# Counting adjacency rows in two steps instead of four, and the wide-row count without TensorE, in a graph attention layer

## The chip, the cores and the metric

The kernel runs on one core of one Trainium2 chip. The metric is the device time of one execution in microseconds (us), the median of several runs. Engines are named as the profile names them: PE (TensorE matmuls), PEld (its weight loads), DVE (VectorE), ACT (ScalarE), POOL (GpSimd) and SP (the queue that issues every transfer here).

## What is computed

For 32 graphs of 512 nodes with 1024 features (16 heads of 64):

```python
Wh = matmul(h, W)                          # 512x1024 by 1024x1024
e = leaky_relu(Wh1 + Wh2)                  # one number per node and head
att = softmax(where(adj == 0, NEG_INF, e)) # adj is 0 or 1
att = att * adj
y = elu(matmul(att, Wh))
x = layernorm(x + y)
```

Since `e` belongs to a node and a head and not to a pair of nodes, the softmax needs of each row of `adj` only how many of its entries are not zero. The second matmul then takes `adj` itself as its weights, and its rows are scaled afterwards.

## The kernel before

The graphs are handled one after the other ("batches", 32 of them). A batch has T = 4 steps of 128 rows each, and then an aggregation. In the code `n = T * b + t` numbers all steps.

**PE.** In step t it multiplies 128 rows of x by W in two halves h of 512 columns (`product`, L223). Numbers are split into a high and a low part, so each half is 8 rounds (k) of 3 matmuls and a step is 48 matmuls. The aggregation (`aggregate`, L249) is 8 groups g of 8 matmuls, in `HP_ORDER`; group g writes bank `g % 4` of `hp_ps`, so from g = 4 on it waits until DVE has emptied that bank (`z_ready`, L253). All four `Wh_low` tiles of a half must be ready for it (L256). Before round k = 2 of the second half of step 3, `count_wide` (L244) multiplies `wide_rows` by `ones` on PE; before the last round PE waits for that number in SBUF (L282), and after the step it reads it into a register and takes one of two branches (with or without `adjT_low`).

**DVE.** In step t of batch b, in this order (L503): `xT_low` for the next step (L389), `add_x` (L412) and `residual_sum` (L417) for tile t of the batch before, the cast of `adjT` to float (L394), the count of entries not zero of adj tile t (L405), `adjT_low` (L398), in step 3 `wide_row` (L517), then for each half `Wh_low` (L426) and `Wh_a` (L430), and `sum_heads` (L435). In step 3 the softmax of tiles 0 to 2 stands between the halves. After step 3 come the softmax of tile 3 and the eight `scale_rows` (L485) that empty the aggregation's banks.

**ACT.** In step t (L328): the exponential of z for tile t of the batch before (L305), `xT_high` for the next step (L301), `adjT_high` (L344), the sum of squares of adj tile t (`adj_sq`, L348), `normalise` (L314) of the tile before, and `Wh_high` (L354) of both halves with `square` (L309) between them. In step 3 it also copies the wide-row number from PSUM (L360) and takes the softmax exponentials (L320).

**POOL** works out bounds (`row_bounds`) and the inverse deviation (`inverse_std`). **SP** issues in each step the loads of `xT`, `x`, `adj` and `adjT` and the store of the step before, each behind the wait that frees its place.

The engines are ordered by semaphores alone; each engine runs its instructions in the order written.

Of the kernel before, what the change touches and what calls it, by code (L numbers as in the profile page):

```python
# [5 lines left out]
P = 128  # L6
BANK = 512
ALU = mybir.AluOpType
ACT = mybir.ActivationFunctionType
# [13 lines left out]
def gat_layer(nc, x, xT, adj, adjT, W, a, out):  # L23
# [7 lines left out]
    with ExitStack() as ctx:  # L31
# [27 lines left out]
        adj_sq_sum = sb("adj_sq_sum", [P, T])  # L59
        wide_row = sb("wide_row", [P, T])  # L60
        wide_rows = sb("wide_rows", [P, 1])
        wide_count = sb("wide_count", [1, 1], I32)
        ones = sb("ones", [P, 1])
        cnt = sb("cnt", [P, 2, T])
# [50 lines left out]
        bound_raw = sem("bound_raw")  # L115
        bound_ready = sem("bound_ready")
        wide_ready = sem("wide_ready")
        wide_summed = sem("wide_summed")
        wide_count_ready = sem("wide_count_ready")
        Wh_done = sem("Wh_done")  # L120
        Wh_high_ready = sem("Wh_high_ready")
# [4 lines left out]
        prob_ready = sem("prob_ready")  # L126
        hp_done = sem("hp_done")
        z_ready = sem("z_ready")
        exp_ready = sem("exp_ready")
        residual_ready = sem("residual_ready")  # L130
        y_ready = sem("y_ready")
# [25 lines left out]
        @block.sync  # L157
        def _(sp):
            ctx_engine[0] = sp

            def load_xT(n, q):
                sp.dma_start(xT_raw[:, q, :, :].rearrange("p k i -> p (k i)"), xT[n, :, :]).then_inc(xT_loaded[q], 16)

            def load_x(n, t):
                sp.dma_start(x_row[:, t, :], x[n, :, :]).then_inc(x_loaded[t], 16)

            def load_adj(n, t):
                sp.dma_start(adj_row[:, t, :].bitcast(I32), adj[n, :, :]).then_inc(adj_loaded[t], 16)

            def load_adjT(n, t):  # L170
                sp.dma_start(adjT_raw[:, t, :].bitcast(I32), adjT[n, :, :]).then_inc(adjT_loaded[t], 16)

            def store(n, t):
                sp.wait_ge(norm_ready, n + 1)
                sp.dma_start(out[n, :, :], z[:, t, :]).then_inc(out_stored[t], 16)

            load_xT(0, 0)
            sp.dma_start(W_place[0], W[0, :, :]).then_inc(W_loaded[0], 16)
            load_xT(1, 1)
            for k in range(1, T):  # L180
                sp.dma_start(W_place[k], W[k, :, :]).then_inc(W_loaded[k], 16)
            for k in range(T, K):
                sp.wait_ge(W_low_ready, k - T + 1)
                sp.dma_start(W_place[k - T], W[k, :, :]).then_inc(W_loaded[k - T], 16)
            sp.dma_start(e_buf[:].rearrange("p q d -> p (q d)"), a.to_broadcast([P, 2 * D])).then_inc(a_loaded, 16)
            for t in range(T):
                load_adj(t, t)
                load_adjT(t, t)
            for t in range(T):
                load_x(t, t)  # L190

            def batch(b, first, last):
                for t in range(T):
                    n = T * b + t
                    if t < T - 2 or not last:

                        sp.wait_ge(xT_low_ready, n + 1)
                        load_xT(n + 2, t % 2)
                    if not first:
                        sp.wait_ge(residual_ready, n - T + 1)  # L200
                        load_x(n, t)
                        if t > 0:
                            store(n - T - 1, t - 1)
                    if not last:
                        sp.wait_ge(cnt_ready, n + 1)
                        sp.wait_ge(adj_sq_ready, n + 1)
                        load_adj(n + T, t)
                        sp.wait_ge(adjT_low_ready, n + 1)
                        load_adjT(n + T, t)
                if not first:  # L210
                    store(T * b - 1, T - 1)

            over_batches(batch)
            for t in range(T):
                store(T * (B - 1) + t, t)
            for t in range(T):
                sp.wait_ge(out_stored[t], 16 * B)

        @block.tensor
        def _(pe):  # L220
# [20 lines left out]
                            if k == K - 1:  # L241
                                done.then_inc(Wh_done, 1)

            def count_wide(b):  # L244
                pe.wait_ge(wide_ready, b + 1)
                nc.tensor.matmul(hp_ps[0][0:1, 0:1], wide_rows[:], ones[:],
                                 start=True, stop=True).then_inc(wide_summed, 1)

            def aggregate(b, first, adj_parts):  # L249
                for g, (t, h) in enumerate(HP_ORDER):  # L250
                    cols = slice(h * BANK, (h + 1) * BANK)
# [15 lines left out]
            def batch(b, first, last):  # L267
                if first:
                    first_products()
                for t in range(2 if first else 0, T):  # L270
                    n = T * b + t
                    pe.wait_ge(xT_low_ready, n + 1)
                    for h in range(HALVES):

                        pe.wait_ge(Wh_a_ready, 2 * (n - 2) + h + 1)
                        for k in range(K):
                            if t == T - 1 and h == 1 and k == 2:
                                if not first:
                                    pe.wait_ge(z_ready, 8 * b)
                                count_wide(b)  # L280
                            if t == T - 1 and h == 1 and k == K - 1:
                                pe.wait_ge(wide_count_ready, b + 1)  # L282
                            done = product(t, k, h)
                        done.then_inc(Wh_done, 1)

                wide = pe.value_load(wide_count[0:1, 0:1], min_val=0, max_val=N)
                pe.wait_ge(adjT_low_ready, T * b + T)
                with pe.If(wide > 0):
                    aggregate(b, first, (adjT_high, adjT_low))
                with pe.Else():  # L290
                    aggregate(b, first, (adjT_high,))
# [4 lines left out]
        def _(act):  # L296
            ctx_engine[0] = act

            def split_xT(n, q, loads):
                act.wait_ge(xT_loaded[q], 16 * loads)  # L300
                nc.scalar.activation(xT_high[:, q, :, :], xT_raw[:, q, :, :], ACT.Copy).then_inc(xT_high_ready, 1)  # L301

            def exp_z(m, t, place=e_place):

                nc.scalar.activation(place[t], z[:, t, :], ACT.Exp).then_inc(exp_ready, 1)  # L305

            def square(m, t, place=e_place):
                act.wait_ge(mean_ready, m + 1)
# [19 lines left out]
            def batch(b, first, last):  # L328
                for t in range(T):
                    n = T * b + t  # L330
                    if not first:
                        act.wait_ge(z_ready, 8 * (b - 1) + HP_AFTER[t])
                        if t > 1:

                            act.wait_ge(sq_ready, n - T - 1)
                        exp_z(n - T, t)
                    if not (first and t == 0) and (t < T - 1 or not last):

                        act.wait_ge(Wh_done, 2 * n)
                        split_xT(n + 1, (t + 1) % 2, 2 * b + (t + 1) // 2 + 1)  # L340
                    act.wait_ge(adjT_float, n + 1)
                    if not first:
                        act.wait_ge(hp_done, 8 * b)
                    nc.scalar.activation(adjT_high[:, t, :], adjT_raw[:, t, :], ACT.Copy).then_inc(adjT_high_ready, 1)  # L344
                    act.wait_ge(adj_loaded[t], 16 * (b + 1))
                    if not first or t > 0:
                        act.wait_ge(adj_sq_ready, n)
                    nc.scalar.activation(adj_sq[:], adj_row[:, t, :].bitcast(I32), ACT.Square,  # L348
                                         accum_out=adj_sq_sum[:, t:t + 1]).then_inc(adj_sq_ready, 1)
                    if not first and t > 0:  # L350
                        normalise(n - T - 1, t - 1)
                    for h in range(HALVES):
# [3 lines left out]
                        if h == 0 and not first:  # L356
                            square(n - T, t)
                        if h == 0 and t == T - 1:
                            act.wait_ge(wide_summed, b + 1)
                            nc.scalar.activation(wide_count[:], hp_ps[0][0:1, 0:1], ACT.Copy)\  # L360
                                .then_inc(wide_count_ready, 1)
                            softmax_exp(b, 0)
                if not first:
                    normalise(T * b - 1, T - 1)
# [6 lines left out]
            act.wait_ge(sq_ready, m)  # L371
            for t in range(T):
                act.wait_ge(z_ready, 8 * b + HP_AFTER[t])
                exp_z(m + t, t, e_place_last)
                if t > 0:
                    square(m + t - 1, t - 1, e_place_last)
# [7 lines left out]
        def _(dve):  # L384
# [23 lines left out]
            def add_x(b, m, t, place=e_place):  # L408

                dve.wait_ge(exp_ready, m + 1)  # L410
                dve.wait_ge(x_loaded[t], 16 * (b + 1))
                nc.vector.scalar_tensor_tensor(place[t], place[t], 1.0, x_row[:, t, :],  # L412
                                               ALU.min, ALU.add).then_inc(residual_ready, 1)

            def residual_sum(m, t, place=e_place):
                dve.wait_ge(residual_ready, m + 1)
# [86 lines left out]
            def batch(b, first, last):  # L503
                for t in range(T):
# [5 lines left out]
                        add_x(b - 1, n - T, t)  # L510
                        residual_sum(n - T, t)
                    adjT_to_float(b, t)
                    count_neighbours(b, n, t, first and t == 0)
                    split_adjT(n, t)
                    if t == T - 1:
                        dve.wait_ge(adj_sq_ready, n + 1)
                        nc.vector.tensor_scalar(wide_row[:], adj_sq_sum[:], WIDE * WIDE, None, ALU.is_gt, ALU.add,  # L517
                                                accum_out=wide_rows[:]).then_inc(wide_ready, 1)
                    split_Wh(n, t, 0, first and t == 0)
                    if t == T - 1:  # L520
                        exponents(b, 0, first)
# [21 lines left out]
        def _(pool):  # L543
# [34 lines left out]
            def batch(b, first, last):  # L578
                for t in range(T):
                    n = T * b + t  # L580
                    row_bounds(n, t, first and t == 0)
                    if not first:
                        inverse_std(n - T, t)

# [33 lines left out]
```

## Time and profile before

| what | us |
|---|---|
| median of 3 runs (2009.01 to 2013.69) | 2010.07 |
| the profiled execution | 2004.73 |
| its span, first to last instruction | 2002.9 |
| PE busy | 1891.2 (94%) |
| DVE busy | 1480.4 (74%) |
| ACT busy | 855.0 (43%) |
| POOL busy | 305.2 (15%) |
| DMA, mean | 137 GB/s |

The span is shorter than the profiled execution by 1.8 us, which is start and end of the launch. Busy shares are means over the whole span; where an engine idles and what ends it stands in the view of waits, and the order of single instructions in the timeline, where each row gives the start, the duration, engine, line, operation and tiles, and in brackets the idle time before it with what ended it. PE starts a matmul before the one before it has ended, so the distance of two starts is what one costs.

### The profile page before, as it was taken

The numbers are of one execution on the slowest core, as the hardware profiler recorded it, in microseconds if no ns is written. First come the engines' busy times: TensorE is split into PE (matmuls) and PEld (weight loads), VectorE is DVE, ScalarE is ACT, GpSimd is POOL, SyncE is SP. The second block draws the span as 40 slices with busy tenths as digits, with TensorE's granted clock in tenths as the row PEclk, the third lists the DMA queues.
The fourth block names the chain that finished last, engine by engine and source line by source line (L and its number), as shares of the span: only waits on it lengthen the run. The fifth ranks groups of instructions, "written<-read, shape, count | busy, mean of one in ns | idle before, by whom it ended". The sixth has DMA issues, their size and how long they took to land.

```text
span 2002.9 us, 28614 instructions
## 1 busy us (share of the span) xinstructions
PE 1891.2 (94%) x8256; PEld 1551.2 (77%) x8256; DVE 1480.4 (74%) x2825; ACT 855.0 (43%) x1385; POOL 305.2 (15%) x1034
## 2 busy tenths in 40 slices
PE   7999999999999999999999999999999999999995
PEld 6877787777787777877778777778777787777784
DVE  5777777777777777777777777777777777777776
ACT  4334443344443444444444434443444443344434
POOL 0111111111111111111111111111111111111112
PEclk9999999999999999999999999999999999999998
DMA  7234433334333444334443334443344443334322
GB/s 283 90 133 137 147 135 127 126 136 168 126 126 125 141 153 147 121 128 139 136 160 125 127 122 147 157 136 118 127 152 136 147 136 126 126 136 168 126 95 85
DMA packets 93477, 273.99 MB, mean 137 GB/s; under 512 B 10384, under 2 KB 10384, under 8 KB 93328
## 3 DMA queue, kind: packets, MB, share of 16 engines
q1 hardware_dynamic: 93456, 273.72, 39.9%
q8 instruction: 12, 0.20, 0.0%
q14 instruction: 9, 0.07, 0.0%
HBM read 206.57 MB, written 67.11 MB: 137 GB/s over the span
## 4 chain that ended last, share of the span: by engine, by line
PE 50%; DVE 27%; ACT 14%; issue 8%; ACTq 1%; POOL 0%; DVEq 0%; DMA 0%; POOLq 0%
PE hp_ps L259 12%; PE hp_ps L261 12%; PE Wh_ps L228 9%; PE Wh_ps L230 9%; PE Wh_ps L229 9%; DVE z L417 6%; DVE xT_low L389 6%; DVE e_buf L412 5%; ACT Wh_high L354 4%; ACT z L314 4%; DVE Wh_low L426 3%; DVE Wh_a L430 3%; ACT e_buf L309 2%; ACT adj_sq L348 2%; DVE adjT_raw L394 2%
## 5 line engine op out<-in xcount | busy, mean ns | idle before, releaser
L228 PE MATMUL Wh_ps<-W_high,xT_high 128*128 128x512 f32 x2048 | 809.8, 395 | 11.4 <-DVE W_low L495 7.8
L229 PE MATMUL Wh_ps<-W_high,xT_low 128*128 128x512 f32 x2048 | 804.1, 393 | 0.0
L230 PE MATMUL Wh_ps<-W_low,xT_high 128*128 128x512 f32 x2048 | 803.9, 393 | 0.0
L228 PEld LDWEIGHTS Wh_ps<-W_high,xT_high 128*128 128x128 f32 x2048 | 389.6, 190 | 93.4 <-issue 7.8
L230 PEld LDWEIGHTS Wh_ps<-W_low,xT_high 128*128 128x128 f32 x2048 | 388.8, 190 | 82.1
L229 PEld LDWEIGHTS Wh_ps<-W_high,xT_low 128*128 128x128 f32 x2048 | 389.9, 190 | 80.3
L426 DVE TENSOR_TENSOR Wh_low<-Wh_ps,Wh_high 128x512 fp32r<-128x512 f32 x256 | 177.1, 692 | 304.8 <-ACT Wh_high L354 302.4
L344 ACT ACTIVATE adjT_high<-adjT_raw 128x512 fp32r<-128x512 f32 x128 | 80.9, 632 | 751.3 <-DVE adjT_raw L394 751.3
L261 PE MATMUL hp_ps<-Wh_low,adjT_high 128*128 128x512 f32 x1024 | 398.5, 389 | 1.9 <-issue 1.9
L259 PE MATMUL hp_ps<-Wh_high,adjT_high 128*128 128x512 f32 x1024 | 398.7, 389 | 0.0
L485 DVE TENSOR_TENSOR z<-hp_ps,att_scale 128x512 f32<-128x512 f32 x256 | 171.3, 689 | 134.9 <-PE hp_ps L261 129.2
L557 POOL TENSOR_TENSOR cnt<-nodes,cnt 128x1 f32<-128x1 f32 x128 | 24.7, 193 | 1399.3 <-DVE nonzero L405 1399.3
L259 PEld LDWEIGHTS hp_ps<-Wh_high,adjT_high 128*128 128x128 f32 x1024 | 192.2, 188 | 44.3 <-issue 3.3
L261 PEld LDWEIGHTS hp_ps<-Wh_low,adjT_high 128*128 128x128 f32 x1024 | 192.2, 188 | 39.3
L354 ACT ACTIVATE Wh_high<-Wh_ps 128x512 fp32r<-128x512 f32 x256 | 148.9, 582 | 132.0 <-PE Wh_ps L230 131.9
L430 DVE TENSOR_TENSOR Wh_a<-Wh_ps,a_sum 128x512 f32<-128x512 f32 x256 | 174.3, 681 | 0.0
L305 ACT ACTIVATE e_buf<-z 128x1024 f32<-128x1024 f32 x126 | 132.7, 1054 | 90.4 <-DVE z L485 90.4
L389 DVE TENSOR_TENSOR xT_low<-xT_raw,xT_high 128x1024 fp32r<-128x1024 f32 x128 | 155.6, 1215 | 5.6 <-ACT xT_high L301 5.6
L435 DVE TENSOR_REDUCE head_sum<-Wh_a 128x16 f32<-128x1024 f32 x128 | 156.2, 1220 | 4.4
L314 ACT ACTIVATE z<-z,shift,rstd 128x1024 f32<-128x1024 f32 x128 | 157.4, 1230 | 2.2 <-POOL shift L575 2.2
L417 DVE SCALAR_TENSOR_TENSOR z<-z,e_buf 128x1024 f32<-128x1024 f32 x126 | 154.4, 1225 | 4.3
L412 DVE SCALAR_TENSOR_TENSOR e_buf<-e_buf,x_row 128x1024 f32<-128x1024 f32 x126 | 153.6, 1219 | 0.0
(61 smaller groups left out, 1180.0 us busy)
## 6 DMA issues: line engine op xcount, KB each, us to landing
xT_raw<-in_xT SPq DMA_DIRECT2D x128, 512.0 KB, 4.5
x_row<-in_x SPq DMA_DIRECT2D x128, 512.0 KB, 3.3
out<-z SPq DMA_DIRECT2D x128, 512.0 KB, 2.9
adj_row<-in_adj SPq DMA_DIRECT2D x128, 256.0 KB, 3.2
adjT_raw<-in_adjT SPq DMA_DIRECT2D x128, 256.0 KB, 3.4
z<-in_W SPq DMA_DIRECT2D x8, 512.0 KB, 5.4
e_buf<-in_a SPq DMA_DIRECT2D x1, 1024.0 KB, 8.3
```

The lines of the kernel that those rows point to most:

```text
L228: nc.tensor.matmul(to, high, W_high[:, k, cols], start=(k == 0), stop=False)
L229: nc.tensor.matmul(to, low, W_high[:, k, cols], start=False, stop=False)
L230: return nc.tensor.matmul(to, high, W_low[:, k, cols], start=False, stop=(k == K - 1))
L259: nc.tensor.matmul(hp_ps[g % 4][:], weights, Wh_high[:, j, cols], start=(j == 0 and part is adjT_high), stop=False)
L261: done = nc.tensor.matmul(hp_ps[g % 4][:], weights, Wh_low[:, j, cols], start=False, stop=(j == T - 1 and part is adj_parts[-1]))
L314: nc.scalar.activation(z[:, t, :], z[:, t, :], ACT.Identity, bias=shift[:, t:t + 1], scale=rstd[:, t:t + 1]).then_inc(norm_ready, 1)
L354: nc.scalar.activation(Wh_high[:, t, h * BANK:(h + 1) * BANK], Wh_ps[t % 2][h][:], ACT.Copy).then_inc(Wh_high_ready, 1)
L389: nc.vector.tensor_tensor(xT_low[:, q, :, :], xT_raw[:, q, :, :], xT_high[:, q, :, :].bitcast(F32), ALU.subtract).then_inc(xT_low_ready, 1)
L412: nc.vector.scalar_tensor_tensor(place[t], place[t], 1.0, x_row[:, t, :], ALU.min, ALU.add).then_inc(residual_ready, 1)
L417: nc.vector.scalar_tensor_tensor(z[:, t, :], z[:, t, :], 0.0, place[t], ALU.max, ALU.add, accum_out=row_sum[:, t:t + 1]).then_inc(y_ready, 1)
L426: nc.vector.tensor_tensor(Wh_low[:, t, cols], Wh_ps[t % 2][h][:], Wh_high[:, t, cols].bitcast(F32), ALU.subtract).then_inc(Wh_low_ready, 1)
L430: nc.vector.tensor_tensor(Wh_a[:, cols], Wh_ps[t % 2][h][:], a_sum[:, cols], ALU.mult).then_inc(Wh_a_ready, 1)
```

## The change

The count of entries not zero and the sum of squares of the adj tiles move: tiles 0 and 1 in step 0, tiles 2 and 3 in step 1, none in steps 2 and 3 (DVE, ACT, POOL's `row_bounds`, and SP's loads of `adj`). `wide_row` moves from step 3 to step 1. Its 128 partial numbers are then brought into one partition by a transfer that SP issues at the start of step 2, and DVE takes their maximum in step 3; the matmul on PE, the wait before it and the copy on ACT go. On ACT, exp(z) becomes relu(-z) and then exp(-that), with the `xT_high` split between the two, so that DVE's minimum with 1 becomes an addition of -1.

```diff
@@ SP
+                    if t == 2:
+                        sp.wait_ge(wide_ready, b + 1)
+                        sp.dma_start(wide_flat[:], wide_rows[:]).then_inc(wide_moved, 16)
...
-                        sp.wait_ge(cnt_ready, n + 1)
-                        sp.wait_ge(adj_sq_ready, n + 1)
-                        load_adj(n + T, t)
+                        for u in range(2 * t, min(2 * t + 2, T)):
+                            sp.wait_ge(cnt_ready, T * b + u + 1)
+                            sp.wait_ge(adj_sq_ready, T * b + u + 1)
+                            load_adj(T * b + u + T, u)
@@ PE
-            def count_wide(b):
-                pe.wait_ge(wide_ready, b + 1)
-                nc.tensor.matmul(hp_ps[0][0:1, 0:1], wide_rows[:], ones[:],
-                                 start=True, stop=True).then_inc(wide_summed, 1)
...
-                            if t == T - 1 and h == 1 and k == 2:
-                                if not first:
-                                    pe.wait_ge(z_ready, 8 * b)
-                                count_wide(b)
@@ ACT
+            def below_zero(m, t, place=e_place):
+                nc.scalar.activation(place[t], z[:, t, :], ACT.Relu, scale=-1.0).then_inc(below_ready, 1)
             def exp_z(m, t, place=e_place):
-                nc.scalar.activation(place[t], z[:, t, :], ACT.Exp).then_inc(exp_ready, 1)
+                act.wait_ge(below_ready, m + 1)
+                nc.scalar.activation(place[t], place[t], ACT.Exp, scale=-1.0).then_inc(exp_ready, 1)
...
-                        exp_z(n - T, t)
+                        below_zero(n - T, t)
                     if not (first and t == 0) and (t < T - 1 or not last):
                         act.wait_ge(Wh_done, 2 * n)
                         split_xT(n + 1, (t + 1) % 2, 2 * b + (t + 1) // 2 + 1)
+                    if not first:
+                        exp_z(n - T, t)
...
-                    nc.scalar.activation(adj_sq[:], adj_row[:, t, :].bitcast(I32), ACT.Square, ...
+                    for u in range(2 * t, min(2 * t + 2, T)):
+                        act.wait_ge(adj_loaded[u], 16 * (b + 1))
+                        if not first or u > 0:
+                            act.wait_ge(adj_sq_ready, T * b + u)
+                        ...
+                        nc.scalar.activation(adj_sq[:], adj_row[:, u, :].bitcast(I32), ACT.Square, ...
...
-                            act.wait_ge(wide_summed, b + 1)
-                            nc.scalar.activation(wide_count[:], hp_ps[0][0:1, 0:1], ACT.Copy)\
-                                .then_inc(wide_count_ready, 1)
@@ ACT, after the last batch
+                below_zero(m + t, t, e_place_last)
                 exp_z(m + t, t, e_place_last)
@@ DVE
-                nc.vector.scalar_tensor_tensor(place[t], place[t], 1.0, x_row[:, t, :],
-                                               ALU.min, ALU.add).then_inc(residual_ready, 1)
+                nc.vector.scalar_tensor_tensor(place[t], place[t], -1.0, x_row[:, t, :],
+                                               ALU.add, ALU.add).then_inc(residual_ready, 1)
...
-                    count_neighbours(b, n, t, first and t == 0)
+                    for u in range(2 * t, min(2 * t + 2, T)):
+                        count_neighbours(b, T * b + u, u, first and u == 0)
                     split_adjT(n, t)
-                    if t == T - 1:
-                        dve.wait_ge(adj_sq_ready, n + 1)
+                    if t == 1:
+                        dve.wait_ge(adj_sq_ready, T * (b + 1))
                         nc.vector.tensor_scalar(wide_row[:], adj_sq_sum[:], WIDE * WIDE, None, ALU.is_gt, ALU.add,
                                                 accum_out=wide_rows[:]).then_inc(wide_ready, 1)
+                    if t == T - 1:
+                        dve.wait_ge(wide_moved, 16 * (b + 1))
+                        nc.vector.tensor_reduce(wide_count[:], wide_flat[:], AX.X, ALU.max).then_inc(wide_count_ready, 1)
@@ POOL
-                    row_bounds(n, t, first and t == 0)
+                    for u in range(2 * t, min(2 * t + 2, T)):
+                        row_bounds(T * b + u, u, first and u == 0)
```

## Rows read from the trace of the kernel before

**Rows 1.** The page, part 1: engine, busy us (share of the span), instructions.
```profile
PE 1891.2 (94%) x8256; PEld 1551.2 (77%) x8256; DVE 1480.4 (74%) x2825; ACT 855.0 (43%) x1385; POOL 305.2 (15%) x1034
```
**Rows 2.** The waits, whole span: us in total, times, longest us.
```profile
ACT adjT_high L344 <- DVE adjT_raw L394: 751.3, 128, 11.2
...
PE hp_ps L246 <- DVE wide_row L517: 77.4, 31, 2.5
```
**Rows 3.** Timeline of PE, one batch: start us, duration us, instruction.
```profile
876.87 0.39 PE L228 MATMUL Wh_ps<-W_high,xT_high 128*128 128x512 f32 x1
...
916.09 0.39 PE L230 MATMUL Wh_ps<-W_low,xT_high 128*128 128x512 f32 x1
919.00 0.19 PE L246 MATMUL hp_ps<-ones,wide_rows 128*1 128x1 f32 x2 [2.53 <-DVE wide_row L517]
919.12 0.50 PE L228 MATMUL Wh_ps<-W_high,xT_high 128*128 128x512 f32 x1
919.46 0.39 PE L229 MATMUL Wh_ps<-W_high,xT_low 128*128 128x512 f32 x1
```
**Rows 4.** Stretches: us, busy PE, PEld, DVE, ACT, POOL, PEclk, DMA share, GB/s.
```profile
862.36:923.34 60.98, 58.45 (x260) 48.05 (x259) 45.89 (x89) 26.38 (x43) 9.36 (x32) 1.00 0.40 138
923.34:985.67 62.33, 59.79 (x260) 49.08 (x260) 47.09 (x93) 26.38 (x43) 9.43 (x32) 0.97 0.41 138
...
979.60:983.10 3.50, 3.11 (x9) 2.50 (x10) 2.00 (x8) 2.91 (x7) 1.13 (x6) 0.51 0.37 133
```
**Rows 5.** Timeline of DVE in the same batch.
```profile
891.04 1.22 DVE L389 TENSOR_TENSOR xT_low<-xT_raw,xT_high 128x1024 fp32r<-128x1024 f32 x1
...
902.18 1.21 DVE L389 TENSOR_TENSOR xT_low<-xT_raw,xT_high 128x1024 fp32r<-128x1024 f32 x1
...
913.32 1.22 DVE L389 TENSOR_TENSOR xT_low<-xT_raw,xT_high 128x1024 fp32r<-128x1024 f32 x1
914.45 1.22 DVE L412 SCALAR_TENSOR_TENSOR e_buf<-e_buf,x_row 128x1024 f32<-128x1024 f32 x1
...
918.16 0.72 DVE L398 TENSOR_TENSOR adjT_low<-adjT_raw,adjT_high 128x512 fp32r<-128x512 f32 x1
...
918.87 0.08 DVE L517 DVE_READ_ACCUMULATOR wide_row<-adj_sq_sum 128x1 f32 x1
920.38 0.69 DVE L426 TENSOR_TENSOR Wh_low<-Wh_ps,Wh_high 128x512 fp32r<-128x512 f32 x1 [1.44 <-ACT Wh_high L354]
...
928.66 0.69 DVE L485 TENSOR_TENSOR z<-hp_ps,att_scale 128x512 f32<-128x512 f32 x1
```
**Rows 6.** Timeline of ACT in the same batch, step 3.
```profile
910.73 1.05 ACT L305 ACTIVATE e_buf<-z 128x1024 f32<-128x1024 f32 x1
911.68 1.05 ACT L301 ACTIVATE xT_high<-xT_raw 128x1024 fp32r<-128x1024 f32 x1
...
918.03 0.61 ACT L348 ACTIVATE adj_sq<-adj_row 128x512 bf16<-128x512 int32 x1
918.55 0.19 ACT L348 ACTIVATION_READ_ACCUMULATOR adj_sq<-adj_row 128x1 f32 x1
918.64 1.23 ACT L314 ACTIVATE z<-z,shift,rstd 128x1024 f32<-128x1024 f32 x1
```
**Rows 7.** Groups by line and shape, whole span: busy us, mean ns, idle before.
```profile
L435 DVE TENSOR_REDUCE head_sum<-Wh_a 128x16 f32<-128x1024 f32 x128 | 156.2, 1220 | 4.4
...
L517 DVE TENSOR_SCALAR_CACHE_REDUCE wide_row<-adj_sq_sum 128x4 f32<-128x4 f32 x32 | 4.6, 144 | 0.0
...
L301 ACT ACT_TABLE_LOAD x1 | 1.3, 1283 | 0.7 <-PEq L595 0.7
```
**Rows 8.** SP's timeline, issue of step 2; and the page's landings.
```profile
899.61 0.34 SPq L162 DMA_DIRECT2D xT_raw<-in_xT  x1
...
xT_raw<-in_xT SPq DMA_DIRECT2D x128, 512.0 KB, 4.5
```
**Rows 9.** Timeline of DVE at the end of the span.
```profile
1993.14 1.23 DVE L412 SCALAR_TENSOR_TENSOR a_sum<-a_sum,x_row 128x1024 f32<-128x1024 f32 x1 [2.72 <-ACT a_sum L305]
```

More of the change, by code:

```diff
@@ L61, in gat_layer @@
         wide_rows = sb("wide_rows", [P, 1])
+        wide_flat = sb("wide_flat", [1, P])
         wide_count = sb("wide_count", [1, 1], I32)
@@ L117, in gat_layer @@
         wide_ready = sem("wide_ready")
-        wide_summed = sem("wide_summed")
+        wide_moved = sem("wide_moved")
         wide_count_ready = sem("wide_count_ready")
@@ L128, in gat_layer @@
         z_ready = sem("z_ready")
+        below_ready = sem("below_ready")
         exp_ready = sem("exp_ready")
@@ L344, in batch @@
                     nc.scalar.activation(adjT_high[:, t, :], adjT_raw[:, t, :], ACT.Copy).then_inc(adjT_high_ready, 1)
[L345 to L349, printed above, removed]
+                    for u in range(2 * t, min(2 * t + 2, T)):
+                        act.wait_ge(adj_loaded[u], 16 * (b + 1))
+                        if not first or u > 0:
+                            act.wait_ge(adj_sq_ready, T * b + u)
+                        if not first and u == 0:
+                            act.wait_ge(wide_ready, b)
+                        nc.scalar.activation(adj_sq[:], adj_row[:, u, :].bitcast(I32), ACT.Square,
+                                             accum_out=adj_sq_sum[:, u:u + 1]).then_inc(adj_sq_ready, 1)
                     if not first and t > 0:
```

## The prediction, written before the changed kernel was run

> **What bounds the kernel now.** Read the busy shares first: PE is busy for 94% of the span [rows 1], so the question is what the other 6% are. The view of waits answers it: apart from the start, PE has one wait that repeats, in 31 of 32 batches, for 77.4 us: it stands at L246, the little matmul that sums `wide_rows`, for DVE's `wide_row` [rows 2]. Then the timeline of one batch. Step 0 begins at 876.87 and the last product before the stall at 916.09; these are 173 matmuls apart (three steps of 48 and 30 of step 3, less one), so one costs 39.22 / 173 = 0.2267 us [rows 3], a step 48 x 0.2267 = 10.88, a batch of 256 without a stall 58.04. Measured from aggregation to aggregation a batch takes 60.98, so the stall costs 2.94: 2.53 of waiting and some 0.4 for the two small matmuls and the restart. One batch in three takes 62.33, with a mean clock of 0.97; in that one the 3.50 us from the end of the stall on have 0.51 [rows 4], which is the lower of PE's two levels, 1.2 GHz instead of 2.4. That costs another 62.33 - 60.98 = 1.35.
>
> Why is `wide_row` late? Follow DVE and ACT. Call S_t the start of `xT_low` in step t: S_1 = 891.04, S_2 = 902.18, S_3 = 913.32, 11.14 apart [rows 5], while PE's steps are 10.88 long. It is a ring: DVE's `xT_low`, `add_x`, `residual_sum` and cast, ACT's `adjT_high`, `adj_sq`, `normalise`, `Wh_high`, `square`, `Wh_high`, then DVE's `Wh_low`, `Wh_a`, `sum_heads`, and `xT_low` again. PE's step 1 starts at 876.87 + 10.88 = 887.75, so S_1 is 3.29 behind its step; it cannot be earlier, since it follows the end of PE's step 0. S_3 is 3.80 behind 909.51. `wide_row` stands 5.6 us into that ring (ends at 918.87 + 0.08 = 918.95) and PE wants it at 916.09 + 0.23 = 916.32.
>
> **The change part by part.** *The count leaves PE.* The stall, 2.94 a batch, is gone at its place. What is late next? Without it PE runs on, and everything that DVE does in the aggregation stands 2.94 later to PE. Bank 0 must be emptied before group 4 (L253). PE would start group 4 at 909.51 + 10.88 + 32 x 0.2267 = 927.64; before, the first `scale_rows` ended at 928.66 + 0.69 = 929.35 [rows 5], which the stall covered. So a new wait appears there, of 929.35 - 927.64 = 1.71 unless DVE's chain moves.
>
> *The moved rows move it.* An `adj_sq` holds ACT from 918.03 to 918.64, 0.61 [rows 6]. In step 1 there are two: the second waits for the first one's accumulator (918.55 + 0.19 = 918.74), so it adds 0.71 and some 0.03 for the semaphore, 0.74, and S_2 comes 0.74 later. Step 2 has none: S_3 comes 0.74 - 0.61 = 0.13 later. Step 3 has none: `Wh_low`, which waits for ACT with DVE idle for 1.44 [rows 5], comes 0.61 sooner, and all that follows it up to the first `scale_rows` is DVE's own chain. So that ends at 929.35 + 0.13 - 0.61 = 928.87, and the new wait is 928.87 - 927.64 = 1.23. Step 0 has room (S_1 is set by PE). The two counts of DVE in steps 0 and 1 lie beside ACT's longer work; POOL, which is busy 15% [rows 1], takes its part in the same way. The restart behind a wait: the accumulator read ended at 918.95, the second product started at 919.46, of which 0.23 is the first one; 0.28, with the small matmuls in it. I take 0.2 (bounds 0.05 and 0.4). The new loss is 1.43 a batch.
>
> *Transfer and maximum.* SP issues the transfer in step 2, behind the store and the loads of step 1. Before, the next thing it issued stood at 899.61; the longer `adj_sq` (0.74) and one more adj load move that to some 901. A transfer of 512 KB takes 4.5 us to land [rows 8]; with that for the small one it is there at 905.5, and DVE wants it at 919: 13 us of cover, and it would have to take 18 us to cost anything. The `xT` load behind it gets later by under 2 us and lands at 906.5; its reader is the split at 911.68 [rows 6]. The maximum itself, over 128 elements of one partition, is between 0.14 (L517) and 1.22 (a reduction of 1024, L435) [rows 7]; near the former, 0.25. DVE's `adjT_low` issues 0.63 after 918.16 + 0.13, and `Wh_low` cannot start before 920.38 - 0.48 = 919.90, so up to 0.98 is free; at the upper end it costs 0.24 x 31 = 7 us. PE's last round would start at 909.51 + 5.44 + 7 x 0.68 = 919.71, and the number is there at 919.2. If the register read behind it takes up to 1.2 us more, the wait at group 4 swallows it, as that depends on DVE alone.
>
> *The relu.* Each tile gets one more ACT instruction of the exponential's size, 0.95 from start to start [rows 6]: 126 x 0.95 = 120 us of ACT. ACT idles 751.3 us before `adjT_high` [rows 2], 5.9 a step, so its length is covered; what counts is when `exp` ends. It would start at 910.73 + 2 x 0.95 = 912.63 and end at 913.68; `add_x` starts at 914.45, so 0.77 is left. `xT_high` keeps its place. Cost nothing, for a gain I see no reason. DVE's instruction in `add_x` changes only its operations: nothing, at most a few per cent of 1.22. In the tail nothing covers it: the last tile's exponential ends DVE's wait of 2.72 ahead of its last `add_x` [rows 9], so +1.1 (0.95 and a semaphore).
>
> *The clock.* A fall stands behind the stall of 2.5 us in one batch of three [rows 4]. I take it that 1.2 us doesn't bring one: some 10 x 1.35 = 14 us gained, bounds 0 and 14.
>
> **Sum.** Against the profiled span: 2002.9 - 31 x (2.94 - 1.43) - 14 + 1.1 = 2002.9 - 46.8 - 14 + 1.1 = 1943.2. With 1.83 around it the profiled execution would take 1945.0. The median of the runs before is 2010.07 against 2004.73, 1.0027 times; 1945.0 x 1.0027 = 1950.
>
> **Rivals.** *Slower: relu changes ACT's table.* The trace has one table load, 1.283 us, for Copy, Exp, Square and Identity together [rows 7]; it has no Relu. If Relu and Exp don't share a table, each tile has two loads. Then `exp` ends at 913.68 + 2.57 = 916.25, and `add_x` is 1.80 late, in each of steps 1, 2 and 3: group 4 waits 5.4 more, 1.43 + 5.4 - 2.94 = 3.9 a batch over before, 121 us, with the falls of the clock kept: 2010 + 121 + 1 = 2132. It decides from 0.5 us of lateness a step on (1.5 in three steps eat the gain), so one load would do. For it: no row shows a Relu. Against it: four functions already share one.
> The Trainium skill (ScalarE: Activation LUTs, Table sets: the hidden batching unit) says that cheap functions, relu among them, are part of every table set, and the single load for four functions agrees with that as far as it goes; no run here shows a Relu yet, and by this rule there is no load. The same page (What ACT_TABLE_LOAD costs) puts a switch at about 2.66 us with its drain; by that figure the lateness would be 2 x 2.66 - 0.77 = 4.55 a step and the time, as an estimate, some 2390 us.
>
> *The falls of the clock stay*: a wait of 1.2 in the same place of each batch. 1950 + 14 = 1964. For it: any idling might do it; against it: two of three waits twice as long bring none.
>
> *Group 4 doesn't wait*: if DVE's softmax chain gets shorter by more than 1.2, or ACT's ring doesn't bind. 1950 - 31 x 1.43 = 1906. For it: the ring is some 0.3 longer than a step only; against it: the chain from `Wh_low` to `scale_rows` (8.3 us) isn't touched.
>
> *Steps 2 and 3 don't win back* what step 1 loses (another ring takes over, as one through DVE's counts): first `scale_rows` 0.6 later, 1950 + 31 x 0.6 = 1969.
>
> *The change doesn't take the wait away*: the number comes later than PE wants it by as much as before, through the transfer or the register read. Then about 2010. Only 18 us of landing would do it.
>
> **How the numbers follow.** Forecast 0.62 (own range 1939 to 1961); falls stay 0.12; not won back 0.10; group 4 doesn't wait 0.08; table loads 0.05; wait remains 0.03. From 1925 to 1972 lie the first three: 0.84. What this measurement can tell from no change is about 0.2%, 4 us. Faster by more than that: 0.62 + 0.12 + 0.10 + 0.08 + 0.02 = 0.94; within it 0.01; slower 0.05.
>
> **What would show it.** In the changed profile: no wait at L246; in the waits a new row of PE's L259 for DVE's z (L485 of before), some 30 times and 1.2 to 1.3 long; batches of some 59.5, with a clock of 1.00 in each; S_2 some 0.74 later behind its PE step than before and S_3 as before; one table load; ACT some 120 us busier with no wait of `add_x` for `exp` outside the tail; the maximum at 0.15 to 0.4 us with no wait for the transfer. The prediction is wrong if PE's new wait is under 0.5 or over 2, if the clock still falls, or if DVE waits for ACT's exponential in the middle.

## The result and the profile after

Four runs of the changed kernel have a median of 1946.37 us (1944.29 to 1949.78), against 2009.94 for the kernel before; the ratio is 0.9682, with a 95% interval of 0.9663 to 0.9701. 1950 was forecast, from 1925 to 1972. The profiled execution took 1945.23 us with a span of 1943.4; the sum in the prediction gave 1945.0 and 1943.2.

The page of the changed kernel, part 1, as in [rows 1]:

```profile
PE 1875.4 (96%) x8192; PEld 1537.0 (79%) x8192; DVE 1485.5 (76%) x2857; ACT 979.6 (50%) x1481; POOL 274.7 (14%) x1034
```

Its groups by line and shape, as in [rows 7], with the new instructions:

```profile
L304 ACT ACTIVATE e_buf<-z 128x1024 f32<-128x1024 f32 x126 | 132.8, 1054 | 90.7 <-DVE z L492 90.7
...
L529 DVE TENSOR_REDUCE wide_count<-wide_flat 1x1 int32<-1x128 f32 x32 | 8.5, 267 | 0.0
...
L300 ACT ACT_TABLE_LOAD x1 | 1.3, 1283 | 0.7 <-PEq L607 0.7
```

ACT is busier by 979.6 - 855.0 = 124.6 us, which is mostly the relu (L304), and there is still one table load: Relu shares the table of Copy, Exp, Square and Identity. The maximum takes 0.267 us and DVE doesn't wait before it.

The waits of the changed kernel (us in total, times, longest), to be held against [rows 2]:

```profile
ACT adjT_high L349 <- DVE adjT_raw L401: 596.5, 128, 10.3
...
PE hp_ps L262 <- DVE z L492: 29.5, 28, 1.1
```

PE's 77.4 us for `wide_row` are gone. What is there instead is the wait that the prediction named: PE's group 4 for DVE's first `scale_rows`, 28 times, 1.05 each. ACT's idle time before `adjT_high`, ahead of which the relu stands, shrank by 155 us.

One batch of the changed kernel, from aggregation to aggregation, with the columns of [rows 4]:

```profile
1015.34:1074.81 59.47, 58.42 (x258) 47.91 (x257) 46.06 (x90) 30.25 (x47) 8.46 (x32) 1.00 0.41 141
```

PE's timeline at group 4 of that aggregation, against [rows 3]:

```profile
1023.90 0.50 PE L262 MATMUL hp_ps<-Wh_high,adjT_high 128*128 128x512 f32 x1 [1.05 <-DVE z L492]
1024.23 0.39 PE L264 MATMUL hp_ps<-Wh_low,adjT_high 128*128 128x512 f32 x1
```

59.47 instead of 60.98, at a clock of 1.00. Why the new wait is as long as it is stands in DVE's timeline of that batch, which answers [rows 5]:

```profile
985.99 1.22 DVE L396 TENSOR_TENSOR xT_low<-xT_raw,xT_high 128x1024 fp32r<-128x1024 f32 x1
...
997.89 1.22 DVE L396 TENSOR_TENSOR xT_low<-xT_raw,xT_high 128x1024 fp32r<-128x1024 f32 x1
...
1008.42 1.22 DVE L396 TENSOR_TENSOR xT_low<-xT_raw,xT_high 128x1024 fp32r<-128x1024 f32 x1
1009.55 1.22 DVE L419 SCALAR_TENSOR_TENSOR e_buf<-e_buf,x_row 128x1024 f32<-128x1024 f32 x1
...
1013.88 0.27 DVE L529 TENSOR_REDUCE wide_count<-wide_flat 1x1 int32<-1x128 f32 x1
1014.88 0.69 DVE L433 TENSOR_TENSOR Wh_low<-Wh_ps,Wh_high 128x512 fp32r<-128x512 f32 x1 [0.74 <-ACT Wh_high L363]
...
1023.15 0.69 DVE L492 TENSOR_TENSOR z<-hp_ps,att_scale 128x512 f32<-128x512 f32 x1
```

S_1 to S_2 is 11.90 (11.14 before), S_2 to S_3 10.53: the second `adj_sq` of step 1 costs 0.76, its absence in step 2 gives 0.61 back, and step 3 gives 0.61 more (from S_3 to the start of the first `scale_rows` 14.73 instead of 15.34). The first `scale_rows` ends at 1023.84 and PE starts again 0.06 later. The view counts idle time from the modelled end of the matmul before, 0.16 after the point where the next could have started; so 1.05 of idle is 1.21 of waiting. On the mean of the 28 batches with this wait, a batch takes 59.49, which is 1.45 more than the 58.04 that PE alone would need; the 0.24 beside the wait is the restart and what stands around it.

ACT's timeline in steps 1 and 3 of that batch, which answers [rows 6]:

```profile
990.71 0.61 ACT L357 ACTIVATE adj_sq<-adj_row 128x512 bf16<-128x512 int32 x1
991.23 0.19 ACT L357 ACTIVATION_READ_ACCUMULATOR adj_sq<-adj_row 128x1 f32 x1
991.45 0.63 ACT L357 ACTIVATE adj_sq<-adj_row 128x512 bf16<-128x512 int32 x1
...
992.08 1.23 ACT L317 ACTIVATE z<-z,shift,rstd 128x1024 f32<-128x1024 f32 x1
...
1007.72 1.05 ACT L308 ACTIVATE e_buf<-e_buf 128x1024 f32<-128x1024 f32 x1
```

The second `adj_sq` starts 0.74 after the first, not 0.61, as it waits for the first one's accumulator. The exponential ends at 1008.77, 0.78 before DVE's addition of x at 1009.55.

### The profile page after: what moved, and what is told of

Same layout as the page of the kernel before. It is cut to its first block, busy times and chain, and to the rows that moved or that the text cites. A ratio compares the mean times of both kernels' runs of the same rounds, so it can differ in the third digit from the quotient of the medians.

```text
span 1943.4 us, 28645 instructions
## 1 busy us (share of the span) xinstructions
PE 1875.4 (96%) x8192; PEld 1537.0 (79%) x8192; DVE 1485.5 (76%) x2857; ACT 979.6 (50%) x1481; POOL 274.7 (14%) x1034
## 4 chain that ended last, share of the span: by engine, by line
PE 36%; DVE 35%; ACT 14%; issue 12%; DMA 1%; DVEq 1%; ACTq 1%; SPq 0%; POOL 0%; POOLq 0%
PE Wh_ps L238 7%; PE Wh_ps L236 7%; PE Wh_ps L237 7%; PE hp_ps L262 7%; PE hp_ps L264 7%; DVE z L424 6%; DVE xT_low L396 6%; ACT z L317 5%; DVE e_buf L419 5%; DVE Wh_a L437 5%; ACT Wh_high L363 5%; DVE Wh_low L433 4%; DVE head_sum L442 2%; DVE adjT_raw L401 2%; ACT adj_sq L357 1%
## 5 line engine op out<-in xcount | busy, mean ns | idle before, releaser
L236 PE MATMUL Wh_ps<-W_high,xT_high 128*128 128x512 f32 x2048 | 798.4, 390 | 12.0 <-DVE W_low L502 7.7
L236 PEld LDWEIGHTS Wh_ps<-W_high,xT_high 128*128 128x128 f32 x2048 | 385.5, 188 | 92.9 <-issue 7.7
L237 PEld LDWEIGHTS Wh_ps<-W_high,xT_low 128*128 128x128 f32 x2048 | 385.3, 188 | 80.0
L262 PE MATMUL hp_ps<-Wh_high,adjT_high 128*128 128x512 f32 x1024 | 405.3, 396 | 32.6 <-DVE z L492 29.5
L304 ACT ACTIVATE e_buf<-z 128x1024 f32<-128x1024 f32 x126 | 132.8, 1054 | 90.7 <-DVE z L492 90.7
```

Source lines behind the costliest of these rows:

```text
L236: nc.tensor.matmul(to, high, W_high[:, k, cols], start=(k == 0), stop=False)
L237: nc.tensor.matmul(to, low, W_high[:, k, cols], start=False, stop=False)
L262: nc.tensor.matmul(hp_ps[g % 4][:], weights, Wh_high[:, j, cols], start=(j == 0 and part is adjT_high), stop=False)
```

## The experiments

Seven kernels were run. Each ratio is to the kernel before on the same chip (medians 2009.67 for the first four, 2008.3 for the last three).

### The rows alone, the count left on PE

```diff
 # from the kernel before
-                    count_neighbours(b, n, t, first and t == 0)
+                    for u in range(2 * t, min(2 * t + 2, T)):
+                        count_neighbours(b, T * b + u, u, first and u == 0)
...
-                    if t == T - 1:
-                        dve.wait_ge(adj_sq_ready, n + 1)
+                    if t == 1:
+                        dve.wait_ge(adj_sq_ready, T * (b + 1))
```

(and the same move of `adj_sq`, `row_bounds` and the loads).

> The kernel before with only the adj rows moved to steps 0 and 1 and wide_row moved to step 1; the sum over partitions stays on PE, at its place in step 3, and ACT's copy of it stays behind the square. My theory: the wait was for a late wide_row, not for work of PE. So the wait before the little matmul goes. The copy on ACT then ends at about 921.05 on the clock of the batch shown (921.39 + 0.14 less 0.48) and PE's last round wants it at 919.71: a new wait of about 1.3 in front of the last round, and by then group 4 has none, as its bank is emptied at 928.87 and PE comes to it at 929.2. Batches of 59.5 to 59.7, 1943 to 1950 us, 0.966 to 0.970 of before, as the whole change. Rival: the sum on PE itself, with its two small matmuls and the way back through ACT, is what costs, so that it has to leave PE: then batches stay over 60.5, and the time over 1985.

Measured: 1980.93 us, ratio 0.9861 (0.9832 to 0.9889). Both expectations missed: the gain is less than half of what my theory gave, and batches are 60.44, not over 60.5 with a wait for the old reason. PE's timeline of one batch tells it:

```profile
1027.64 0.39 PE L231 MATMUL Wh_ps<-W_low,xT_high 128*128 128x512 f32 x1
1027.96 0.19 PE L247 MATMUL hp_ps<-ones,wide_rows 128*1 128x1 f32 x2
1028.08 0.50 PE L229 MATMUL Wh_ps<-W_high,xT_high 128*128 128x512 f32 x1
1028.41 0.39 PE L230 MATMUL Wh_ps<-W_high,xT_low 128*128 128x512 f32 x1
...
1031.40 0.39 PE L231 MATMUL Wh_ps<-W_low,xT_high 128*128 128x512 f32 x1
1032.67 0.50 PE L229 MATMUL Wh_ps<-W_high,xT_high 128*128 128x512 f32 x1 [0.88 <-ACT wide_count L364]
1033.01 0.39 PE L230 MATMUL Wh_ps<-W_high,xT_low 128*128 128x512 f32 x1
1033.24 0.40 PE L231 MATMUL Wh_ps<-W_low,xT_high 128*128 128x512 f32 x1
1034.26 0.47 PE L260 MATMUL hp_ps<-Wh_high,adjT_high 128*128 128x512 f32 x1 [0.63 <-issue]
1034.57 0.39 PE L262 MATMUL hp_ps<-Wh_low,adjT_high 128*128 128x512 f32 x1
```

The wait before the little matmul is gone, as the theory said. The second product behind the little matmuls still comes 1028.41 - 1027.64 - 2 x 0.227 = 0.32 late, which I had left out. The wait for ACT's copy is there: 1.16 (1033.01 against 1031.40 + 2 x 0.227). And then comes something that I had not priced, a gap that ends by "issue": 1034.57 - 1033.24 - 2 x 0.227 = 0.88. The view names nothing that PE waited for; the program has the register read and the branch at this place, and the gap shows only where the count comes late (here and in the next experiment; the last one, with an early count, has none). Together these are some 2.35 of the 2.4 by which the batch (60.44) exceeds 58.04. So a late count costs twice, once for itself and once for the read behind it. Neither lies under the wait for the bank: PE now comes to group 4 so late that the bank is empty, and that wait is gone. This run doesn't yet say whether the sum can stay on PE; the last experiment does.

### The other way of the count alone

```diff
 # from the kernel before; wide_row stays in step 3
+                    if t == T - 1:
+                        sp.wait_ge(wide_ready, b + 1)
+                        sp.dma_start(wide_flat[:], wide_rows[:]).then_inc(wide_moved, 16)
...
                                                 accum_out=wide_rows[:]).then_inc(wide_ready, 1)
+                        dve.wait_ge(wide_moved, 16 * (b + 1))
+                        nc.vector.tensor_reduce(wide_count[:], wide_flat[:], AX.X, ALU.max).then_inc(wide_count_ready, 1)
```

(and no `count_wide` on PE, no copy on ACT).

> The kernel before with only the way of the count changed: wide_row stays in step 3, SP issues the transfer there as soon as it is ready, and DVE takes the maximum right behind wide_row, waiting for the transfer. My theory: the transfer is free only because it has a step and a half of cover. Here wide_row ends at 918.95, the transfer is issued by 919.4 and lands 3.6 us later, at 923; PE waits at its last round from 919.71, and Wh_low of step 3 starts at 923.3 instead of 920.38, so the first scale_rows ends 2.8 later, at 932.2, against group 4 at 927.64 without waits: 4.5 of waiting and some 0.3 of restarts a batch, 62.8 instead of 60.98. Time 2010 + 31 x 1.8 = 2066, ratio 1.028, a little more if the clock falls more often. Rival: leaving TensorE is the gain, whatever the place; then the wait before the little matmul is gone and the time is under 1990.

Measured: 2007.3 us, ratio 0.9991 (0.9977 to 1.0006), no change. The rival falls, and so does the size in my theory. Its waits:

```profile
DVE wide_count L513 <- DMA wide_flat<-wide_rows: 62.6, 32, 2.0
...
PE Wh_ps L233 <- DVE wide_count L513: 41.2, 31, 1.4
...
PE hp_ps L259 <- issue: 20.9, 30, 0.8
```

Two batches of it, with the columns of [rows 4]:

```profile
988.49:1050.70 62.21, 60.16 (x257) 49.09 (x257) 45.98 (x90) 26.22 (x42) 9.38 (x33) 0.97 0.39 134
1050.70:1111.37 60.67, 58.59 (x256) 47.89 (x257) 45.96 (x90) 26.23 (x42) 9.45 (x33) 1.00 0.40 138
```

The places are right in part: DVE now waits for the transfer, and PE at its last round, with the same gap for the register read behind it. But the wait of 4.5 at group 4, the main term of my theory, does not occur at all. The transfer landed in 1.9 us (median), not the 3.6 which it takes in the changed kernel; there two loads of `adj` and one of `adjT` are issued right ahead of it, here the last load ahead of it is issued 3.3 us before (981.28 against 984.56 in one batch). That these loads make the difference fits the two runs, but was not tried alone. So `Wh_low` of step 3 starts 0.74 later than before, counted from S_3, and not 2.9, a batch is 60.67 and not 62.8, and every second one has a clock of 0.97 (every third before). Neither half of the change brings its gain alone: the rows without an early copy 1.4%, the transfer without early rows nothing.

### The relu taken away

```diff
 # from the changed kernel
-                        below_zero(n - T, t)
...
-                nc.scalar.activation(place[t], place[t], ACT.Exp, scale=-1.0).then_inc(exp_ready, 1)
+                nc.scalar.activation(place[t], z[:, t, :], ACT.Exp).then_inc(exp_ready, 1)
...
-                nc.vector.scalar_tensor_tensor(place[t], place[t], -1.0, x_row[:, t, :], ALU.add, ALU.add)
+                nc.vector.scalar_tensor_tensor(place[t], place[t], 1.0, x_row[:, t, :], ALU.min, ALU.add)
```

> The changed kernel without the relu: exp(z) at the place where the changed kernel has its exponential, and the minimum with 1 in DVE's addition of x as before. My theory: the relu lies under ACT's idle time, exp ends 0.78 before the addition of x needs it, so only the last tile's 1 us goes: span 1942.4 against 1943.4, time 1944 to 1946, ratio 0.968. Batches still 59.49 with the same wait of 1.05 at group 4. Rival: the relu is in the ring of DVE and ACT after all; then each of three steps gets up to 0.95 shorter and the wait at group 4 goes: 1900 to 1905.

Measured: 1948.39 us, ratio 0.9689 (0.966 to 0.9717), not to be told from the changed kernel's 0.9682. Its waits still hold PE's group 4, 28 times, and its batches are 59.47:

```profile
PE hp_ps L262 <- DVE z L490: 29.1, 28, 1.1
```

So the relu is hidden in the middle. The span (1948.3) was to be 1942.4: 5 us more arose in the first three batches (there both kernels lose time for another reason, below), and in the tail the one microsecond that the relu should cost there isn't to be found. From DVE's first addition of x after the last batch to the end are 1948.3 - 1927.89 = 20.41 us without the relu, and 1943.4 - 1923.01 = 20.39 with it. The timeline of DVE and POOL says why. Without the relu:

```profile
1927.89 1.22 DVE L417 SCALAR_TENSOR_TENSOR e_buf<-e_buf,x_row 128x1024 f32<-128x1024 f32 x1
...
1933.10 1.27 POOL L579 TENSOR_TENSOR var_eps<-var,eps 128x1 f32<-128x1 f32 x1
1934.45 1.53 POOL L581 TENSOR_TENSOR rstd<-var_eps,half_power 128x1 f32<-128x1 f32 x1
1936.06 0.19 POOL L584 TENSOR_TENSOR shift<-minus_mean,rstd 128x1 f32<-128x1 f32 x1
```

And in the changed kernel:

```profile
1923.01 1.22 DVE L419 SCALAR_TENSOR_TENSOR e_buf<-e_buf,x_row 128x1024 f32<-128x1024 f32 x1
...
1928.21 0.19 POOL L581 TENSOR_TENSOR var_eps<-var,eps 128x1 f32<-128x1 f32 x1
1928.48 0.54 POOL L583 TENSOR_TENSOR rstd<-var_eps,half_power 128x1 f32<-128x1 f32 x1
...
1929.02 1.23 DVE L419 SCALAR_TENSOR_TENSOR Wh_a<-Wh_a,x_row 128x1024 f32<-128x1024 f32 x1 [0.73 <-ACT Wh_a L308]
```

The relu makes DVE wait 0.73 there, and in that gap POOL's small operations take 0.19 and 0.54 instead of 1.27 and 1.53 beside DVE's two-input instructions. `normalise` on ACT, which waits for POOL, starts about 1 us sooner (7.3 instead of 8.4 behind that first addition), and the microsecond that the relu adds on ACT is made up.

### The first bank emptied sooner

```diff
 # from the changed kernel; split_Wh calls "between" behind its first instruction
-                    split_Wh(n, t, 1, False)
+                    split_Wh(n, t, 1, False, (lambda: scale_rows(b, 0, first)) if t == T - 1 else None)
...
-                scale_rows(b, 0, first)
                 scale_rows(b, 1, first)
```

> The changed kernel with one more move: DVE empties the first bank of the aggregation (scale_rows 0) right behind Wh_low of the second half of step 3, ahead of Wh_a, sum_heads and the softmax of tile 3. My theory: what is left of a batch over 58.04 is PE's wait for that bank (1.05 and 0.4 of restart). The bank is then empty at 1020.6 on the clock of the batch at 1015 to 1032, and PE wants it at 1022.85; bank 1 stays at 1024.45 against 1024.66, bank 2 at 1026.2 against 1026.5. So batches of 58.0 to 58.2, span 1899 to 1905, time 1902 to 1909, ratio 0.946 to 0.950. Rival: something else is as late (Wh_low of the second half, bank 1, the register read), so that the wait only moves by a group: batches of 58.8 or more, time over 1922.

Measured: 1912.78 us, ratio 0.9518 (0.9493 to 0.9544); span 1905.0. One batch, with the columns of [rows 4]:

```profile
996.62:1054.80 58.18, 58.18 (x258) 47.98 (x257) 46.01 (x90) 30.27 (x47) 8.46 (x32) 1.00 0.43 144
```

PE is busy for all of the batch, and its waits hold no row for DVE in the middle. The first two matmuls of this aggregation, behind the read of the flag:

```profile
996.62 0.44 PE L262 MATMUL hp_ps<-Wh_high,adjT_high 128*128 128x512 f32 x1
996.90 0.39 PE L264 MATMUL hp_ps<-Wh_low,adjT_high 128*128 128x512 f32 x1
```

What was left of a batch in the changed kernel was the wait for that bank, as the theory said; the ratio is a little over the range I gave (0.946 to 0.950), the profiled execution (1906.8) in it.

### All four tiles in step 0

```diff
 # from the changed kernel, in all four places
-                    for u in range(2 * t, min(2 * t + 2, T)):
+                    for u in range(4 * t, min(4 * t + 4, T)):
...
-                    if t == 1:
+                    if t == 0:
                         dve.wait_ge(adj_sq_ready, T * (b + 1))
```

> The changed kernel with all four adj tiles counted and squared in step 0, and wide_row there. My theory: in the changed kernel S_2 is late by what the second adj_sq of step 1 adds, and S_3 by what of it is left; with none in steps 1 to 3 both are set by PE's own steps: S_2 1.0 earlier, S_3 0.66 earlier (1007.76 instead of 1008.42 on the clock of the batch shown), and PE's wait for the first bank falls from 1.05 to about 0.4: batches of 58.8 to 58.9, time 1925 to 1930, ratio 0.957 to 0.961. Rival: the place of adj_sq doesn't matter to the ring, or step 0 has no room for four: batches of 59.4 or more, ratio 0.968 or higher.

Measured: 1926.54 us, ratio 0.9594 (0.9577 to 0.961). Its wait at group 4, and one batch:

```profile
PE hp_ps L262 <- DVE z L492: 13.4, 28, 0.5
```
```profile
1006.73:1065.53 58.80, 58.32 (x257) 47.98 (x256) 46.23 (x90) 30.57 (x46) 7.94 (x32) 1.00 0.42 143
```

Batches of 58.80, with a wait of 13.4 / 28 = 0.48 where about 0.4 was expected. Step 3 was late by what step 1 had to do for the third and fourth tile: from S_1 to S_3 are 21.76 here, against 22.43 in the changed kernel. That is 0.67 less where 0.66 was worked out from the ring of DVE and ACT, and a batch is shorter by 0.69.

### Both moves

The edits of the two runs above, together in the changed kernel.

> The changed kernel with both moves: all four adj tiles in step 0, and the first bank of the aggregation emptied right behind Wh_low of the second half. My theory: the kernel with the bank alone is already at PE's own time in the middle (58.17 a batch, no wait of PE for another engine), so the second move adds nothing: 58.1 to 58.2 a batch, time within 0.3% of it, ratio 0.949 to 0.955. Rival: the 0.13 over 58.04 is a late Wh_low or a late bank that the longer lead takes away: 58.05 a batch, 4 us faster.

Measured: 1906.21 us (1898.6 to 1908.07), ratio 0.9483 (0.9455 to 0.951), just under the range of my theory; a batch of 58.03, PE busy throughout:

```profile
1014.00:1072.03 58.03, 58.03 (x258) 48.07 (x257) 46.14 (x90) 30.57 (x46) 7.94 (x32) 1.00 0.43 145
```

This is the fastest of the kernels here, by medians on two chips; its interval overlaps that of the kernel with the bank alone. The 0.14 a batch goes, as the rival had it. Some 0.05 of it stood at the read of the flag: the first two matmuls of the aggregation, 0.28 apart with the bank alone, are 0.23 apart here, where the flag is ready 0.67 sooner. The rest lay in single matmuls behind them, a hundredth of a microsecond each; its cause stays open. PE now takes 256 x 0.2267 = 58.04 a batch and nothing else.

### The count on PE, but early

```diff
 # from the kernel with the rows alone
-                            if t == T - 1 and h == 1 and k == 2:
+                            if t == T - 1 and h == 0 and k == 2:
...  # ACT: ahead of adjT_high instead of behind the square
+                    if t == T - 1:
+                        act.wait_ge(wide_summed, b + 1)
+                        nc.scalar.activation(wide_count[:], hp_ps[0][0:1, 0:1], ACT.Copy)\
+                            .then_inc(wide_count_ready, 1)
                     act.wait_ge(adjT_float, n + 1)
```

> The kernel with the rows moved and the sum left on PE, but one half of a step earlier (second round of the first half of step 3), and with ACT's copy ahead of adjT_high instead of behind the square. No transfer, no maximum, no relu. My theory: what the first such kernel lacked was an early copy; the matmul on PE costs some 0.3 (the two small matmuls), and the wait for the first bank takes that in, since it ends by DVE's time: batches of 59.4 to 59.6 and the time of the whole change, ratio 0.966 to 0.971, with a wait of 0.7 to 1.1 at group 4 and none for the count. Rival: a matmul in the middle and its way back cost of themselves: a wait for the count or the register read stays, batches over 60, ratio over 0.977.

Measured: 1941.24 us, ratio 0.9665 (0.9648 to 0.9682). Its wait at group 4, and one batch:

```profile
PE hp_ps L260 <- DVE z L490: 22.9, 30, 0.8
```
```profile
1013.15:1072.60 59.45, 58.68 (x259) 47.99 (x258) 45.86 (x89) 26.48 (x44) 8.42 (x32) 1.00 0.42 141
```

The whole gain, without transfer, maximum or relu. The wait for the bank is 0.76 instead of 1.05: the 0.3 of the little matmuls lies under it. So neither TensorE's part in the count nor its place on PE was the cost; the count came too late, and what the transfer does for the time is to bring it in early enough. With the first bank emptied sooner the 0.3 would have nothing to lie under, by estimate 31 x 0.3 = 9 us; that was not tried.

## Why the prediction came out

**The stall and its successor** (the first two steps) held: 2.94 a batch went, and the first `scale_rows` is what PE waits for next. The loss was put at 1.43 and is 1.45; S_2 and S_3 came as worked out, to 0.02. The bank and the four tiles moved the wait as the theory says, to nothing and to 0.48.

**The transfer and the maximum** are hidden, as said: 0.267 against 0.25, and 3.6 us of landing where 4.5 was allowed and 18 would have been needed. The register read is under cover in the changed kernel, all but 0.05; the first experiment shows what it costs without.

**The relu** is hidden in the middle (0.78 left where 0.77 was worked out). The table rival is out: one load. That relu is in every table set is what the Trainium skill (ScalarE: Activation LUTs, Table sets: the hidden batching unit) states, and this trace agrees, with 1 load for five functions.

**The tail** is the step that missed: +1.1 was forecast and 0.0 measured, since POOL gained what ACT lost. From the first matmul of the last aggregation to the end are 35.71 us in the kernel before and 35.75 in the changed one. That the sum meets the span to 0.2 even so (1943.2 against 1943.4) is in part luck. In the kernel before, the last of the 31 stalls was shorter than the others:

```profile
1962.89 0.19 PE L246 MATMUL hp_ps<-ones,wide_rows 128*1 128x1 f32 x2 [1.49 <-DVE wide_row L517]
```

That batch took 59.93 and not 60.98, so 1.05 of the saving that the sum counts on was never there, and that about offsets the 1.1 of the tail.

**The clock.** The falls in every third batch are gone with the waits of 2.5, as taken; of eleven, one stays. It comes early on, where PE stands still for 3.14 us, so that not every batch has a clock of 1.00, as the prediction had it. The row of that stretch in the changed kernel:

```profile
183.60:187.00 3.40, 3.40 (x9) 2.68 (x9) 3.03 (x9) 0.23 (x1) 0.00 (x0) 0.50 0.87 307
```

That a wait of this size brings no fall was assumed from waits twice as long, of which two in three bring none, and it held in all 28 batches with a wait of 1.05. It was no certain thing: with the rows alone, where PE pauses for 0.88 and 0.63 close together, four batches have a clock of 0.97, such as the one below, and with the transfer alone, where it pauses for 1.37 and 0.7, every second one.

```profile
607.66:669.79 62.13, 60.56 (x259) 49.04 (x259) 46.04 (x88) 26.55 (x45) 8.42 (x32) 0.97 0.39 136
```

**The number of waits.** The sum took the same loss for 31 batches. It is there in 28, in the aggregations of batches 3 to 30 (counted from 0). From the first aggregation to the second are 58.14 without any wait, from the second to the third 64.08: in the aggregations of batches 1 and 2 PE stands still for another reason, for which its timeline gives only "issue":

```profile
122.76 0.50 PE L264 MATMUL hp_ps<-Wh_low,adjT_high 128*128 128x512 f32 x1 [2.33 <-issue]
...
182.19 0.47 PE L262 MATMUL hp_ps<-Wh_high,adjT_high 128*128 128x512 f32 x1 [3.14 <-issue]
```

In the stretch from 179.0 to 182.2 a queue of the kind "instruction" moves 0.02 MB, and batches 1 and 2 are the first turn of the loop in the program, so it may be code that PE waits for; that is not shown. The kernel with the count early on PE has no such gap in batch 2, and in four of the others the view puts it down to DVE's `Wh_low`. What makes the difference was not tried and stays open: the two gaps come to 5.5 us here, to 1.9 in the kernel before (one gap), and to between 0.4 and 6.7 in the others.

**From the profiled execution to the median.** The step of 1.0027 was not good for anything: the changed kernel's median is 1.0006 of its profiled run, and 13 runs of the kernel before, on one chip, go from 2002.87 to 2013.53. The 5 us that it added are more than the 3.6 by which the forecast lies above the median.

## What to carry to other kernels

When a wait in the middle of a busy engine goes, work out at once what is late next: the same chain of the other engines is now that much later against it, and its next product with a deadline (here an accumulator bank to be emptied) takes over part of the wait; moving that one instruction forward brought 34 us more, half as much again as the 64 of the whole change. A flag that an engine reads to choose its branch has to be ready well ahead: late, it costs the wait and the read behind it, each in every batch. How the flag is brought over matters less than when.

## What the runs showed of the hardware that was not expected

- POOL's operations on 128x1 took 0.19 and 0.54 us while DVE waited, and 1.27 and 1.53 beside DVE's additions of two tiles. It is not only so in the tail: POOL's first `bound` took 0.684 on the mean of 128 in the kernel before, where it ran beside DVE's `adjT_low`, and 0.234 in the changed kernel, where it does not. The Trainium skill (GPSIMD Engine Reference, 1. Specifications) lists POOL's SBUF interfaces as shared with VectorE, with contention where the DVE instruction has two SBUF inputs; these rows agree.
- At the read of a flag into a register and the branch PE lost 0.88 us when the flag came late, 0.05 in the changed kernel, where it is there 0.5 us ahead of PE's last round (the first two matmuls behind it are 0.28 apart instead of 0.23), and nothing that shows in the kernel with both moves, where it is there 0.67 sooner.
- The same transfer of 0.5 KB landed in 1.9 us where the last load ahead of it was issued 3.3 us before, and in 3.6 right behind three loads of 256 KB from the same queue.
